# The routing's front and the first half's choice of experts, moved into the second feed-forward stage

**Trace summary.** One profiled execution on the slowest core, in us unless ns is written; L12 is line 12 of the kernel. 1 busy time (PEld: TensorE's weight loads), 2 busy tenths in 40 slices (PEclk: granted clock), 3 DMA queues, 4 the chain that ended last, 5 costly groups with the idle time before them and its releaser, 6 DMA issues. The chain is left out here.

```text
span 1383.9 us, 34803 instructions
## 1 busy us (share of the span) xinstructions
PE 1261.7 (91%) x10236; PEld 1072.3 (77%) x10236; DVE 967.9 (70%) x4100; ACT 766.5 (55%) x1805; POOL 767.5 (55%) x1010
## 2 busy tenths in 40 slices
PE   7899999998676589999779999999999877999998
PEld 5667777776545478888669999998988766888887
DVE  6678888877776346656458787888888755556554
ACT  2388888884372234444337667766676643444443
POOL 2288888884514455555326556565686534245443
PEclk9999999998898999999979999999999999999999
DMA  5199970000121111212112221221221012121221
GB/s 146 45 273 271 271 225 0 0 3 1 35 81 39 38 33 29 32 27 31 19 46 55 51 51 47 51 50 48 56 61 44 24 37 79 31 30 29 29 30 17
DMA packets 102887, 85.27 MB, mean 62 GB/s; under 512 B 10791, under 2 KB 90505, under 8 KB 102490
## 3 DMA queue, kind: packets, MB, share of 16 engines
q1 hardware_dynamic: 84084, 65.51, 17.2%
q0 software_dynamic: 17280, 16.17, 6.6%
q10 hardware_dynamic: 1382, 1.83, 0.5%
HBM read 20.92 MB, written 45.78 MB: 48 GB/s over the span
## 5 line engine op out<-in xcount | busy, mean ns | idle before, releaser
L1973 POOL TENSOR_TENSOR attn_z<-attn_top,attn_z 128x256 f32<-128x256 f32 x256 | 154.5, 614 | 34.8 <-DVE attn_top L1923 34.3
L1923 DVE CUSTOM_DVE_ANT_0 attn_z<-banks,rel_bias 128x128 f32<-128x128 f32 (+1 forms) x512 | 147.3, 354 | 23.2 <-PE banks L2056 17.9
L2492 POOL TENSOR_TENSOR ret_rotated<-ret_twins 128x512 f32<-128x512 f32 x64 | 82.2, 1284 | 133.5 <-DVE ret_twins L2402 133.3
L997 DVE SCALAR_TENSOR_TENSOR moe_block_act<-banks,moe_block_weights,moe_block_gated 128x128 f32<-128x128 f32 x276 | 77.7, 344 | 65.2 <-ACT moe_block_gated L1052 39.4
L2006 ACT ACTIVATE attn_prob<-banks 128x384 f32<-128x384 f32 x256 | 111.6, 488 | 20.8 <-PE banks L2066 14.4
L2555 ACT ACTIVATE ret_normed<-banks,ret_head_shift,ret_head_rstd 128x128 f32<-128x128 f32 x256 | 96.5, 458 | 46.2 <-DVE ret_head_shift L2426 45.8
L1542 DVE SCALAR_TENSOR_TENSOR moe_block_act<-banks,moe_block_weights,moe_block_gated 128x128 f32<-128x128 f32 x276 | 77.7, 344 | 62.9 <-ACT moe_block_gated L1636 35.0
L2066 PE MATMUL banks<-ident,attn_z 128*128 128x128 f32 x768 | 111.1, 280 | 0.7
L2066 PEld LDWEIGHTS banks<-ident,attn_z 128*128 128x128 f32 x768 | 82.3, 140 | 20.8 <-issue 14.2
L2587 PE MATMUL banks<-ret_x_hi,ret_hi 128*128 128x256 f32 x256 | 85.1, 332 | 1.9 <-ACT ret_gate L2548 1.0
L1026 POOL DMA_INDIRECT y_rows<-moe_block_y,moe_taken x37 | 58.7, 1586 | 46.4 <-ACT moe_block_y L1062 38.1
(11 more groups left out here) (359 smaller groups left out, 4085.2 us busy)
## 6 DMA issues: line engine op xcount, KB each, us to landing
slots<-moe_pad SPq DMA_DIRECT2D x12, 2560.0 KB, 22.9
ret_twins<-ret_twins SPq DMA_DIRECT2D x256, 64.0 KB
moe_stage<-in_moe_w SPq DMA_DIRECT2D x4, 576.0 KB, 5.9
bias_reversed<-scratch SPq DMA_DIRECT2D x1, 2048.0 KB, 9.6
y_rows<-moe_pad SPq DMA_DIRECT2D x1, 2048.0 KB, 9.3
back_of_seq<-y_rows SPq DMA_DIRECT2D x16, 128.0 KB, 2.4
out<-x_res SPq DMA_DIRECT2D x8, 256.0 KB
ret_stage<-in_ret_w SPq DMA_DIRECT2D x16, 96.0 KB, 2.1
```

Of the source, the lines that this page charges most:

```text
L997: last = dve.scalar_tensor_tensor(act_f[:, i, at], ps_u[:, i, at], weights[:, s % 2, part, e:e + 1], gated[:, i, at], ALU.mult, ALU.mult)
L1923: last = dve.tensor_tensor_reduce(out=z[:, s, cols], in0=ps_s[:, i, cols], in1=bias, scale=1.0, scalar=-3.0e38, op0=ALU.add, op1=ALU.max, ...
L1973: pool.tensor_tensor(z[:, s, P:WIDTH], top[:, s, 1:2].to_broadcast([P, WIDTH - P]), z[:, s, P:WIDTH], ALU.subtract).then_inc(shifted1, 1)
L2492: pool.tensor_tensor(rotated[:, k % 2], twins[:, k % 2, 0], twins[:, k % 2, 1], ALU.add).then_inc(rotated_ready, 1)
```

**Timings so far.**

| | before |
|---|---|
| median of 3 runs | 1389.17 us (1388.58 to 1391.36) |
| the profiled execution's own time | 1385.64 us |
| its span in the trace | 1383.9 us |
| mean granted TensorE clock | 0.966 |
| busy: TensorE, VectorE, ScalarE, GpSimd | 91%, 70%, 55%, 55% |

**Reference program.**

```python
x = x + 0.5 * lora_ffn(layernorm(x))
x = x + attention(layernorm(x))
x = x + 0.5 * lora_ffn(layernorm(x))          # second feed-forward stage
x = x + 0.5 * moe(layernorm(x))               # routing, shared expert, expert blocks
x = x + retention(layernorm(x))
x = x + 0.5 * moe(layernorm(x))

def moe(x):                                   # 16 experts in 4 groups
    scores = sigmoid(x @ router_w.T)
    s = scores + bias
    group_score = top_k(s.reshape(-1, 4, 4), 2)[0].sum(-1)
    masked = where(in_the_2_best_groups, s, -1.0)
    idx = top_k(masked, 4)[1]
    tw = scores[idx] / (scores[idx].sum() + 1e-20) * 2.5
    routed = sum_e(tw_e * ((silu(x @ gate_e) * (x @ up_e)) @ down_e))
    shared = (silu(x @ sh_gate) * (x @ sh_up)) @ sh_down
    return routed + shared
```

**Modification.** A new `RouteHead` gives the routing's layer norm, transposes and router matmuls as steps that each engine runs between its second feed-forward steps. The tokens are now the stationary operand of the router's matmuls, so that the logits come out with tokens on partitions and aren't transposed. From step 7 on VectorE also runs six of the 24 operations of the first half's choice in each step. `moe_route` keeps the ranking of the first half, the choice of the second, the scatters and the shared expert. The splits of the expert weights move from the last four steps of the stage to the first four, the retention loads from the routing block to the expert blocks, where the splits of those weights come a little later; and several buffers share one arena.

```diff
+class RouteHead:
+        ps_t, ps_logit = banks[:, 6, :], banks[:, 7, 0:GROUP * MOE_E]
...
+            return Steps(dve, GROUPS, 1, [(-1, shift_of), (0, layernorm), (-2, split_x)])
...
+            return Steps(pool, GROUPS, 1, [(0, set_tokens), (0, inverse_std)])
...
+            return Steps(act, GROUPS, 1, [(-2, copy_x_hi), (-1, normalise), (-3, copy_logits)])
...
+            def router(g, _):
+                r_hi, r_lo = w["router"]
...
+                for j in range(GROUP):
+                    hi, lo = (part[:, g, j * P:(j + 1) * P] for part in (x_hi, x_lo))
+                    out = ps_logit[:, j * MOE_E:(j + 1) * MOE_E]
+                    pe.matmul(out, hi, r_hi, start=True, stop=False)
+                    pe.matmul(out, hi, r_lo, start=False, stop=False)
+                    last = pe.matmul(out, lo, r_hi, start=False, stop=True)
+                last.then_inc(routed, 1)
+
+            return Steps(pe, GROUPS, 1, [(-2, transpose_x), (-3, router)])
...
 # moe_route, VectorE
-            layernorm(0)
-            for g in range(GROUPS):
-                if g + 1 < GROUPS:
-                    layernorm(g + 1)
-                shift_of(g)
-                if g >= 2:
-                    split_x(g - 2)
-            split_x(GROUPS - 2)
-            split_x(GROUPS - 1)
+            row_numbers(0)
             done = 0
-            for s in range(SEGS):
-                for i in range(0, TOPK, 3):
-                    topk(s, i, i + 3)
-                    shared(done, done + 1)
-                    done += 1
...
+            for i in range(0, choice.TOPK, 3):
+                choice.topk(dve, 1, i, i + 3)
+                shared(done, done + 1)
+                done += 1
...
 # moe_route, TensorE
-            shared(0, 9)
             rank_tokens(0)
-            shared(9, 19)
+            shared(0, 11)
             rank_tokens(1)
-            shared(19, TILES)
+            shared(11, TILES)
...
 # front_phase
+LOOPS, HEAD_STEPS = 6, GROUPS + 3
+CHOICE_FIRST = SEG // GROUP + 3
...
-            for n in range(GROUPS):
+            route = head.vector(dve)
+            for n in range(HEAD_STEPS):
+                route.at(n, 0, 1)
                 ffn2.at(n)
+                route.at(n, 1)
+                if n == CHOICE_FIRST:
+                    choice.set_pads(dve)
+                if n >= CHOICE_FIRST:
+                    choice.topk(dve, 0, (n - CHOICE_FIRST) * 6, (n - CHOICE_FIRST) * 6 + 6)
+            choice.classes(dve, 0)
...
-            for n in range(GROUPS):
-                ffn2.at(n)
+            route = head.tensor(pe)
+            for n in range(HEAD_STEPS):
+                ffn2.at(n, 0, 1)
+                route.at(n, 0, 1)
+                ffn2.at(n, 1, 3)
+                route.at(n, 1)
+                ffn2.at(n, 3)
...
-def in_last_iteration(engine, iterations, parts, emit):
+def in_first_iteration(engine, iterations, parts, emit):
...
-        if isinstance(it, int) and it == iterations - 1 and k < parts:
+        if isinstance(it, int) and it == 0 and k < parts:
...
 # moe_blocks
+            background(sync)
...
-                if k % 4 == 0 and k // 4 < split[2]:
-                    split[0](act, k // 4)
+                if k % 4 == 0 and 1 <= k // 4 <= split[2]:
+                    split[0](act, k // 4 - 1)
```

More of the change, by code:

```diff
@@ L200, in beside @@
         def beside(engine, which):
-            return [(1, in_last_iteration(engine, GROUPS // U, split[2], split[which]))] if split else []
+            return [(1, in_first_iteration(engine, GROUPS // U, split[2], split[which]))] if split else []
         def in_step(emit, first, many):
@@ L403, with __init__, take @@
               "coef": [1, 4, EDGES], "base": [1, 4, BASE], "region": [P, CLASSES]}
+class Arena:
+    def __init__(self, tensor):
+        self.tensor, self.at = tensor, 0
+    def take(self, shape, dt=F32):
+        size = 1
+        for n in shape[1:]:
+            size *= n
+        part = self.tensor[0:shape[0], self.at:self.at + size]
+        self.at += size
+        if dt != F32:
+            part = part.bitcast(dt)
+        if len(shape) == 3:
+            return part.rearrange("p (a b) -> p a b", a=shape[1])
+        if len(shape) == 4:
+            return part.rearrange("p (a b c) -> p a b c", a=shape[1], b=shape[2])
+        if len(shape) == 5:
+            return part.rearrange("p (a b c d) -> p a b c d", a=shape[1], b=shape[2], c=shape[3])
+        return part
+ARENA, PLACES = 18432, 1640
 class Places:
     INDEX_AT, OPS = 12, 23
-    def __init__(self, nc, ctx, used, tag, w):
+    def __init__(self, nc, arena, used, tag, w):
         def sb(name, shape, dt=F32):
-            return ctx.enter_context(nc.sbuf_tensor(f"{tag}_{name}", shape, dt))
+            return arena.take(shape, dt)
         I32 = mybir.dt.int32
@@ L477, in run, with __init__, sb, sem @@
             ops[i]().then_inc(self.placed, 1)
[L480 to L488, removed]
+class RouteHead:
+    def __init__(self, nc, ctx, tag, used, banks, x_res, ident, neg_half, w, route, after_attention, after_ffn, router_ready):
+        def sb(name, shape, dt=F32):
+            return ctx.enter_context(nc.sbuf_tensor(f"{tag}_{name}", shape, dt))
+        def sem(name):
+            return new_sem(nc, used, f"{tag}_{name}")
+        I32 = mybir.dt.int32
+        rows, x_hi, x_lo, logits = route.rows, route.x_hi, route.x_lo, route.logits
+        stats = sb("stats", [P, TILES, 6])
+        mv = sb("mv", [P, TILES, 2])
+        var_eps = sb("var_eps", [P, TILES])
+        rstd = sb("rstd", [P, TILES])
+        shift = sb("shift", [P, TILES])
+        ps_t, ps_logit = banks[:, 6, :], banks[:, 7, 0:GROUP * MOE_E]
+        stats_done, aggr_done, eps_added, rstd_done = sem("stats_done"), sem("aggr_done"), sem("eps_added"), sem("rstd_done")
+        shift_done, xn_ready, xn_transposed = sem("shift_done"), sem("xn_ready"), sem("xn_transposed")
+        x_hi_ready, x_split, routed, logits_ready = sem("x_hi_ready"), sem("x_split"), sem("routed"), sem("logits_ready")
+        def wait_free(engine, semaphore, value):
+            if value > 0:
+                engine.wait_ge(semaphore, value)
+        def vector(dve):
+            def shift_of(g, _):
+                at = slice(g * GROUP, (g + 1) * GROUP)
+                dve.wait_ge(rstd_done, g + 1)
+                dve.scalar_tensor_tensor(shift[:, at], mv[:, at, 0], -1.0, rstd[:, at], ALU.mult, ALU.mult).then_inc(shift_done, 1)
+            def layernorm(g, _):
+                dve.wait_ge(after_ffn, g + 1)
+                dve.nop(nofuse=True)
+                for j in range(g * GROUP, (g + 1) * GROUP):
+                    last = dve.bn_stats(stats[:, j, :], x_res[:, j, :])
+                last.then_inc(stats_done, 1)
+                dve.wait_ge(stats_done, g + 1)
+                dve.nop(nofuse=True)
+                for j in range(g * GROUP, (g + 1) * GROUP):
+                    last = dve.bn_aggr(mv[:, j, :], stats[:, j, :])
+                last.then_inc(aggr_done, 1)
+            def split_x(g, _):
+                dve.wait_ge(x_hi_ready, g + 1)
+                dve.tensor_tensor(x_lo[:, g, :], ps_t, x_hi[:, g, :].bitcast(F32), ALU.subtract).then_inc(x_split, 1)
+            return Steps(dve, GROUPS, 1, [(-1, shift_of), (0, layernorm), (-2, split_x)])
+        def gpsimd(pool):
+            def set_tokens(g, _):
+                if g == 0:
+                    pool.wait_ge(after_attention, BATCHES)
+                    pool.iota(rows[:, :, ROW_TOKEN:ROW_TOKEN + 1].bitcast(I32), [[P, TILES], [0, 1]], base=0, channel_multiplier=1)
+                    pool.memset(rows[:, :, ROW_TOKEN + 1:], 0.0)
+            def inverse_std(g, _):
+                at = slice(g * GROUP, (g + 1) * GROUP)
+                pool.wait_ge(aggr_done, g + 1)
+                pool.nop(nofuse=True)
+                pool.tensor_scalar(var_eps[:, at], mv[:, at, 1], LN_EPS, None, ALU.add).then_inc(eps_added, 1)
+                pool.wait_ge(eps_added, g + 1)
+                pool.tensor_tensor(rstd[:, at], var_eps[:, at], neg_half[:, 0:GROUP], ALU.pow).then_inc(rstd_done, 1)
+            return Steps(pool, GROUPS, 1, [(0, set_tokens), (0, inverse_std)])
+        def scalar(act):
+            def copy_x_hi(g, _):
+                act.wait_ge(xn_transposed, g + 1)
+                act.copy(x_hi[:, g, :], ps_t).then_inc(x_hi_ready, 1)
+            def normalise(g, _):
+                act.wait_ge(shift_done, g + 1)
+                for j in range(g * GROUP, (g + 1) * GROUP):
+                    last = act.activation(rows[:, j, 0:C], x_res[:, j, :], ACT.Identity, bias=shift[:, j:j + 1], scale=rstd[:, j:j + 1])
+                last.then_inc(xn_ready, 1)
+            def copy_logits(g, _):
+                act.wait_ge(routed, g + 1)
+                act.copy(logits[:, g * GROUP:(g + 1) * GROUP, :].rearrange("p j e -> p (j e)"), ps_logit).then_inc(logits_ready, 1)
```

(142 more changed lines are left out.)

244 lines of the change are left out of this document (123 added, 121 removed).

**Predicted.** The prediction took VectorE, already full, to set the pace of the second feed-forward stage. Routing block -30 us, stage +31 us and retention loads +2 us gave +3 us: 1392 us, range 1381 to 1401.

**After the run.** Change in run time: +0.54%.

The changed kernel takes 1396.81 us (median of 10 runs, 1393.39 to 1401.89) beside 1389.15 us for the kernel before (10 runs). The ratio is 1.0054, 95% interval 1.0039 to 1.0069: slower by 7.7 us. The profiled execution took 1393.34 us, with a span of 1391.5 us and a mean granted TensorE clock of 0.953 (before: 1383.9 us and 0.966).

A forecast was written before the change was run, and what follows sets the result against it.

The forecast's parts named there:

- VectorE sets the pace of the stage: Second feed-forward stage: VectorE is busy 9.39 of 10 us, and a step takes 4.6 us without idle time before the update.
- 42.4 us leave the routing block: Routing block, opening to first ranking: layer norm, transposes, router and the first half's choice leave; net about 30 us given up.
- the nine tiles of the shared expert: TensorE's nine tiles ahead of the ranking return behind it, at 1.37 us each undisturbed, 12.3 us together.
- The choice for the first half costs VectorE 16 us: Feed-forward stage: the first half's choice of experts, estimated as 42.4 us less the front and ten small multiplies (4 us).
- a front of 22 us: Routing block before the change: layer norm, transposes and router estimated at about 22 us of the 42.4 us.
- The stage grows by 31 us: Second feed-forward stage: 32 us of moved VectorE work and 2 us of waits, less about 3 us absorbed.
- 2 us are waits: Feed-forward steps: 16 more small matmuls and transposes a step bring TensorE close to VectorE's pace, costing 2 us of waits.
- the forecast had 32: Feed-forward stage: VectorE's moved work, 16 us for eight groups of the front plus 16 us for the first half's choice.
- 3 us absorbed: Tail of the feed-forward stage: its idle time was to absorb about 3 us of the added work.
- 2 us for the retention loads beside the first gathers: Start of the expert blocks: the retention weights' loads now start with the first gathers, costing 2 us.
- The way to a faster kernel: Front fits the feed-forward steps' gaps and extra shared tiles fill scatter idle time: about 1382 us; chance of faster 0.37.

**Why the prediction was right, and which of its terms was mis-sized.**

The forecast was 1392 us (1381 to 1401), slower by 3 us; measured was 1396.81 us, ratio 1.0054, slower by 7.7 us. The direction held, with 0.44 on slower and 0.37 on faster, so close to an even call. Of the mechanism most held: the routing's front and half of the choice leave their block, and cost VectorE as much again in the full feed-forward steps. What the sum had too small were the waits that the front brings along.

**The main cause.** The routing's front (layer norm, transposes, router) was moved from a block of its own into steps whose slowest engine, VectorE, was already full, and each step gained a round trip to GpSimd on top. Between the first and the eighth residual update of the second feed-forward stage the kernel went from 31.2 to 51.5 us. VectorE's busy time there went from 24.9 to 33.4 us; 4.7 us of the 24.9 were two operations that GpSimd's weight splits held up, so its new work is some 13 us. Its idle time went from 6.3 to 18.1 us, and 12.6 us of the 18.1 were waits for the inverse deviation from GpSimd, because the shift that needs it stood first in the next step. With that one operation moved behind the feed-forward operations of its step, the ratio to the kernel before fell from 1.0054 to 1.0012 (0.9996 to 1.0028). So the place of this one operation is worth 5.8 us of the 7.7 us (3 to 9 by the two intervals), and no difference in time from the kernel before is left that the runs can tell. It isn't the whole account of the stretch: in that run's profiled execution the first gathered rows still reach TensorE 7.4 us later than before, as the work moved into the steps stays there. What the block gave up was thus eaten by work and waits in the stage.

**VectorE sets the pace of the stage: right.** It did 9.39 us of work in a window of 10 us before. A step took 4.61 us; with the front in it and without any weight split it took 7.81 us. TensorE isn't far behind: with the shift moved, VectorE waited 5.5 us for it.

**42.4 us leave the routing block, and the nine tiles of the shared expert that stood in them, 12.3 us, come back behind the ranking: right, a little low.** From the ranking to the end of the shared tiles the kernel took 66.9 us before (416.19 to 483.09) and 81.1 us after (411.99 to 493.11), 14.2 us more. With the choice put back in the block the stretch from the ranking to the first gathered block shrank by 9.7 us again, but the way to the ranking grew by 12.4 us, and the kernel stayed at a ratio of 1.0061.

**The choice for the first half costs VectorE 16 us: right within 1.5 us.** It ran from 395.57 to 411.58 us, and some 1.5 us of that were the last operations of the front. The estimate rested on a front of 22 us, which was too short: in the kernel before the block opens at 373.77 and the choice's first operation starts at 399.14, so the front took 25.4 us.

**The stage grows by 31 us, of which 2 us are waits, put down to TensorE: this is the term that was mis-sized.** From the first residual update to the next stage's first work (the block's opening before, the ranking after) the stretch grew from 33.8 to 70.6 us, and with the 1.4 us later start by 38.2 us. VectorE's own work in it grew by 29.8 us (from 25.6 less the 4.7 of hold-ups to 50.7), where the forecast had 32. Its idle time grew from 8.2 to 19.9 us, 11.7 us, where the forecast had 2 us more and 3 us absorbed. The engine was another, too: the waits for GpSimd came to 12.6 us, those for TensorE's projection to 1.8 us. With only one of the three router products TensorE had 64 fewer small matmuls, and the ratio was 1.0072: no gain. The prediction counted what an engine has to do in a step and left out where in the step it asks for another's answer.

**The moved weight splits had no term at all.** Without the four subtractions on GpSimd the ratio was 1.0005 (0.9986 to 1.0023), 6.8 us better. The kernel before paid part of this too: two subtractions stretched operations there, from 1.11 to 3.44 us and from 0.19 to 2.52 us. Their place made no difference clear of the noise: back in the last four steps of the stage the ratio was 1.0045 (1.0029 to 1.0060), and with the subtraction behind the deviation on GpSimd it was 1.0076 (1.0050 to 1.0102). The waits and the splits overlap, so that 5.8 and 6.8 us aren't to be added: in the three longest of the waits a subtraction stood ahead of the deviation.

**2 us for the retention loads beside the first gathers: the size was near, but the loads aren't shown to be the reason.** TensorE waited 5.88 us for the first gathered rows and 4.35 us before, 1.5 us more. GpSimd's timelines, the kernel before and then the changed one, have the first gather at 484.85 and 495.92 us:

```profile
484.85 0.98 POOL L1022 DMA_INDIRECT moe_taken<-slots,moe_index  x1 [15.19 <-POOLq L491]
```

```profile
495.92 0.98 POOL L1043 DMA_INDIRECT moe_taken<-slots,small  x1 [28.59 <-POOLq L55]
```

That is 1.8 us behind the last shared tile before and 2.8 us after, so 1.0 us of the 1.5 passed before any gather was under way; from the gather to TensorE it went from 2.6 to 3.1 us, and at most this 0.5 us can be the loads'. What the 1.0 us was stays open, as no run puts the loads back.

**Summed up:** 38.2 - 42.4 + 14.2 + 1.5 = 11.5 us at the start of the expert blocks, where the forecast had 3. In the profiled pair 3.9 us of it were gone at the end, and that brought the time nearer to the forecast by luck: no term stood for it. Its cause stays open. The part from the first gathered block on took 892.3 to 901.0 us in the eight profiled executions (896.5 in the kernel before, 892.5 in the changed one), so that 3.9 us in one pair is within their scatter; the retention loads and the splits of their weights have also moved in that part.

**The way to a faster kernel** that the prediction named, that the front fits into the steps' gaps and the extra tiles fill time that the scatters leave idle, didn't come about: VectorE had no gap to fill in full steps, and the tiles added more than their undisturbed time.

**What to carry to other kernels.**

Here work that moved into the steps of a pipeline cost its full length, as the engine that sets the pace had to do it, though that engine was busy for only 70% of the kernel. Count such work for that engine alone, and count beside it each answer from another engine that it now asks for in the middle of a step. Put the operation that uses the answer behind work that doesn't need it: here that was one line, and 5.8 us. A long operation of GpSimd wasn't free beside a full VectorE here: a subtraction of 2.61 us cost it some 2.3 us, with the deviation behind it or ahead of it.

**What the runs showed of the hardware.**

- A VectorE operation of 0.16 us on 128x4 elements, with two inputs in SBUF, took 2.56 us when a GpSimd subtraction of 2.61 us had begun 0.06 us ahead of it, and both ended within 0.01 us of each other. The Trainium skill, "SBUF — State Buffer", section "Who interferes with whom", says that a VectorE instruction with two SBUF inputs contends with a GpSimd instruction that reads SBUF, and that the later one blocks fully; this trace agrees, with 2.56 us beside 0.16 us.
- While TensorE waited for VectorE, its granted clock fell. In the window of 350 to 360 us it was 0.50, the lower of its two levels (1.2 GHz, not 2.4), after waits of up to 4.5 us; TensorE was busy for 8.34 us with 39 matmuls there, and before for 7.48 us with 63 at a clock of 1.00. Two matmuls of the stage's projection took 0.63 us there and 0.39 us before. A TensorE that looks busy in such a window is a slower one: with two thirds of the router's matmuls taken out the kernel gained nothing (ratio 1.0072).
